# Layer-1 weights of an attention kernel made by columns on VectorE ahead of the first softmax

**Profiler page.** The page is one execution under the profiler, slowest core; times in us unless marked ns, Lnnn a source line. Parts: engine busy times, 40 slices in busy tenths (PEclk is TensorE's granted clock), DMA queues, the critical chain, the costliest instruction groups (busy, mean ns, idle before and its releaser), DMA issues.

```text
span 142.5 us, 5597 instructions; the slowest of 8 cores (139.1 to 142.5 us)
## 1 busy us (share of the span) xinstructions
PE 120.2 (84%) x1547; PEld 67.3 (47%) x1547; DVE 126.5 (89%) x672; ACT 88.9 (62%) x236; POOL 75.9 (53%) x160
## 2 busy tenths in 40 slices
PE   4779893939999999999999599899999999676150
PEld 1335462526555555555565365556656555232010
DVE  1599997997899999899999969999998999899994
ACT  0173853906868677676859577868594959551071
POOL 7599999898998933242425160424251506050560
PEclk9999999996999999999999999999999999985555
DMA  4999999999999998867667585667600000000000
GB/s 76 249 289 300 294 356 326 347 331 337 177 220 420 334 328 236 268 166 301 199 266 234 233 248 221 212 255 230 253 0 7 2 5 0 7 0 0 0 7 18
DMA packets 3821, 27.61 MB, mean 194 GB/s; under 512 B 624, under 2 KB 880, under 8 KB 2080
## 3 DMA queue, kind: packets, MB, share of 16 engines
q1 hardware_dynamic: 3648, 27.22, 59.7%
q10 hardware_dynamic: 144, 0.04, 0.1%
HBM read 27.13 MB, written 0.13 MB: 191 GB/s over the span
## 4 chain that ended last, share of the span: by engine, by line
PE 64%; DVE 22%; issue 7%; DMA 3%; DVEq 1%; ACT 1%; ACTq 0%
PE ps L454 28%; PE ps L466 17%; DVE we L541 15%; PE ps_b L508 11%; PE ps_b L491 7%; DVE junk L592 5%; DMA par<-params 3%; DVE w_sb L553 1%; DVE nmax L576 1%; ACT pr L380 1%; DVE sc L572 1%; PE ps L508 0%; DVEq L585 0%; DVE ps_b L534 0%; DVEq L591 0%
## 5 line engine op out<-in xcount | busy, mean ns | idle before, releaser
L592 DVE SCALAR_TENSOR_TENSOR junk<-ring,ps_b 128x200 f32<-128x200 f32 x242 | 88.0, 424 | 2.8 <-PE ps_b L508 2.4
L454 PE MATMUL ps<-ring,we 128*64 128x200 f32 x512 | 54.5, 356 | 1.6 <-DVE we L541 1.4
L361 ACT ACTIVATE h<-ps,bias 128x200 f32<-128x200 f32 x128 | 45.3, 432 | 5.6 <-PE ps L454 4.8
L454 PEld LDWEIGHTS ps<-ring,we 128*64 128x64 f32 x512 | 36.8, 144 | 15.3 <-issue 10.5
L466 PE MATMUL ps<-h,par 64*64 64x400 f32 x256 | 34.8, 522 | 4.0 <-ACT h L371 2.3
L371 ACT ACTIVATE h<-ps,par 128x400 f32<-128x400 f32 x64 | 34.6, 600 | 2.0 <-PE ps L466 2.0
L302 POOL TENSOR_SCALAR high<-pr,par 128x201 bf16<-128x201 f32 x16 | 7.1, 443 | 49.7 <-DVE pr L579 49.6
L508 PE MATMUL ps_b<-parts,sel 64*64 64x201 bf16 x492 | 25.6, 268 | 7.3 <-DVE junk L592 4.7
L292 POOL TENSOR_SCALAR we<-par,w_key 128x144 f32<-128x144 f32 x64 | 31.5, 599 | 0.0
L380 ACT ACTIVATE pr<-sc,nmax 128x200 f32<-128x200 f32 x16 | 7.4, 463 | 31.4 <-DVE nmax L576 31.4
L508 PEld LDWEIGHTS ps_b<-parts,sel 64*64 64x64 bf16 x492 | 12.5, 109 | 30.6 <-issue 30.3
(11 more groups left out here) (33 smaller groups left out, 37.6 us busy)
## 6 DMA issues: line engine op xcount, KB each, us to landing
ring<-keys SPq DMA_DIRECT2D x13, 1600.0 KB, 9.5
ring<-keys SPq DMA_DIRECT2D x4, 800.0 KB, 13.4
ring<-keys SPq DMA_DIRECT2D x4, 400.0 KB, 6.9
mask_sb<-mask SPq DMA_DIRECT2D x4, 121.9 KB
par<-params SPq DMA_DIRECT2D x1, 256.0 KB, 4.0
out<-out_t SPq DMA_DIRECT2D x2, 64.0 KB, 4.6
mask_sb<-mask SPq DMA_DIRECT2D x4, 28.1 KB
par<-params ACTq DMA_DIRECT2D x1, 37.0 KB, 4.2
```

Of the source, the lines that this page charges most:

```text
L361: ins = nc.scalar.activation(h1[:, t % 2, j, u * S:(u + 1) * S], ps_1[k % 2][:, u * S:(u + 1) * S], ACT.Relu, bias=bias1[:, 2 * k + u:2 * ...
L454: mm = pe.matmul(ps_1[k % 2][half * H:(half + 1) * H, u * S:(u + 1) * S], we[:, r, :], ring[:, n % RING, i * S:(i + 1) * S], start=True, s ...
L592: nc.vector.scalar_tensor_tensor(out=junk[:, m % JUNK, :], in0=ring[:, n % RING, i * S:(i + 1) * S], scalar=bank[:, j * SC + S:(j + 1) * S ...
```

**Timings so far.**

- median of 3 runs: 144.0 us (143.18 to 149.35)
- span of the profiled execution: 142.5 us (slowest core; the others from 139.1)
- TensorE busy: 120.2 us, 84%
- VectorE busy: 126.5 us, 89%
- ScalarE busy: 88.9 us, 62%
- GpSimd busy: 75.9 us, 53%
- VectorE, 112 rows of `we` (L541): 21.7 us, 274 ns each
- GpSimd, 64 columns of `we` (L292): 31.5 us, 599 ns each
- VectorE, sums over the keys (L592): 88.0 us

**Reference program.**

```python
q = jnp.broadcast_to(query[:, None, :], keys.shape)            # (2048, 200, 128)
att_input = jnp.concatenate([q, keys, q - keys, q * keys], axis=-1)
h1 = jax.nn.relu(jnp.einsum('bsk,kh->bsh', att_input, W1) + b1) # h: 64
h2 = jax.nn.relu(jnp.einsum('bsh,hg->bsg', h1, W2) + b2)        # g: 64
scores = (jnp.einsum('bsg,go->bso', h2, W3) + b3)[..., 0]
scores = jnp.where(mask == 0, -1e9, scores)
weights = jax.nn.softmax(scores, axis=-1)
output = jnp.einsum('bs,bsd->bd', weights, keys)                # (2048, 128)
```

**Change tried.** VectorE still makes rows 0 to 39 row by row, but rows 40 to 127 by columns: 64 `tensor_scalar` instructions of 128x88 ahead of the first softmax, which read `q_t` and `w_key` in SBUF. There are no rows left for later steps. TensorE waits for all 64 columns (`we_columns`) before row 40, and for GpSimd's (`we_slice`) before row 128. GpSimd's instructions write 128 rows in place of 144, and its slices end at columns 40, 50, 58 and 64 in place of 34, 45, 56 and 64. The last bank of PSUM, where `w_key_ps` lies, is free after row 39 in place of row 111.

```diff
-WE_ROWS = 112
-WE_START = 80
-W3_AFTER = 10
-
-SLICES = (34, 45, 56, 64)
+WE_ROWS = 40
+WE_COLUMNS = 128
+
+SLICES = (40, 50, 58, 64)
...
-                    ins = nc.gpsimd.tensor_scalar(we[:, WE_ROWS:, h], q_t[:, WE_ROWS:], w4[:, h:h + 1], w_key[:, h:h + 1],
+                    ins = nc.gpsimd.tensor_scalar(we[:, WE_COLUMNS:, h], q_t[:, WE_COLUMNS:], w4[:, h:h + 1], w_key[:, h:h + 1],
                                                   ALU.mult, ALU.add)
...
                 if 4 * k < WE_ROWS:
                     pe.wait_ge(we_rows, k + 1)
                 elif 4 * k == WE_ROWS:
+                    pe.wait_ge(we_columns, 1)
+                elif 4 * k == WE_COLUMNS:
                     pe.wait_ge(we_slice, 1)
...
-            for k in range(W3_AFTER):
+            for k in range(WE_ROWS // 4):
                 weights(k)
...
             dve.wait_ge(w1_ready, 2)
-            for k in range(W3_AFTER, WE_START // 4):
-                weights(k)
-
-            later = {3: [(weights, k) for k in range(20, 24)], 4: [(weights, k) for k in range(24, 28)]}
+            for h in range(H):
+                ins = nc.vector.tensor_scalar(we[:, WE_ROWS:WE_COLUMNS, h], q_t[:, WE_ROWS:WE_COLUMNS], w4[:, h:h + 1],
+                                              w_key[:, h:h + 1], ALU.mult, ALU.add)
+            ins.then_inc(we_columns, 1)
...
-                for work, *args in later.get(t, []):
-                    work(*args)
```

More of the change, by code:

```diff
@@ L207, in build_program @@
         we_rows = sem("we_rows")
+        we_columns = sem("we_columns")
         we_slice = sem("we_slice")
```

**Estimate beforehand.** The prediction took VectorE's queue to feed TensorE until about 33 us: the first softmax 11.7 us later, less some 3 us given back, net +8.7 us, so 152.5 us, range 143 to 157.

**Outcome.** Slower: a run takes 6.7% more time than it did.

The changed kernel takes 153.1 us (median of 4 runs, 152.63 to 153.76) against 145.1 us of the kernel before (4 runs, 143.18 to 149.35): a ratio of 1.067, 95% interval 1.058 to 1.075. The profiled execution spans 151.7 us against 142.5 us, 9.2 us more. VectorE is busy for 131.3 us (126.5 before), TensorE for 120.8 us (120.2 before).

A forecast was written before the change was run, and what follows sets the result against it.

The forecast's parts named there:

- Where it acts, and that the shift reaches the end: TensorE is fed by VectorE's queue until about 33 us; a start shifted there should reach the end nearly whole.
- GpSimd paces VectorE's columns: Ahead of the first softmax, 26 of VectorE's columns pair off with GpSimd's at about 0.5 us each, to 28.2 us.
- The evidence: Four VectorE copies of three elements, SBUF to SBUF, took 0.46 us each, about GpSimd's pace; new columns were read as alike.
- The sum: 26 columns paced by GpSimd to 28.2 us, 38 free ones to about 34.5 us; first softmax 11.7 us later.
- the undisturbed price: A VectorE column ahead of the first softmax costs 0.15 to 0.19 us without GpSimd, 10 to 12 us for 64.
- the hold-up by GpSimd: 26 of VectorE's columns ahead of the first softmax take about 0.5 us each beside GpSimd; the other 38 run at 0.16 us.
- 3 us given back: Without rows between first softmaxes, TensorE's 2.2 us wait goes and the 6.7 us step (26.23 to 32.95) shortens some 3 us.
- The other side: VectorE isn't held up: columns end near 25 us, softmax 2 us late, 3 us come back, 143 us; no own chance given.

**Why the number was right and its reason mostly wrong.**

The forecast was 152.5 us, with a chance of 0.68 for slower by over 2%; 153.1 us were measured. The main cause is the amount of VectorE work in front of the first softmax: 64 column instructions take 16.5 us where 40 rows took 7.8 us, and with 2.1 us more for four small copies the softmax begins 10.1 us later, at 32.9 us. TensorE and ScalarE stand still for it (TensorE 12.7 us), and later steps give little of it back. With half of the column instructions left out the kernel took 147.0 us. With GpSimd held back until VectorE had made the four copies it took 150.3 us. With the same 88 rows made row by row in that place it took 152.2 us. The number was met by luck, as errors in its terms nearly cancelled.

- **Where it acts, and that the shift reaches the end: right.** The forecast said that TensorE is fed by VectorE's queue until about 33 us and runs without much idle time afterwards. The step of rows 40 to 47 was 10.8 us late, the last layer-1 step 9.5 us, and the span grew by 9.2 us.
- **GpSimd paces VectorE's columns: wrong, and this is the step that failed.** The forecast took 0.16 us for an undisturbed column and 0.5 us for one beside GpSimd, of which there were to be 26. Undisturbed it is 0.239 us (15.3 us for 64, with GpSimd idle). In the changed kernel, where GpSimd was at work beside the first 11 us of them, it is 0.258 us on average. Where GpSimd was at work beside all columns, it was 0.26 us (64 columns) and 0.27 to 0.29 us (32 columns). GpSimd's share of the 16.5 us is 1.2 us, not 9 us. The price sits in the instruction itself: with 40 elements in place of 88 it was still 0.229 us. One row instruction costs 0.193 us, so 64 columns can't beat 40 rows in that place. The Trainium skill's page VectorE: DVE Perf Modes says in the section on the TRN2 errata that a fixed latency is exposed between Vector instructions that read SBUF, and that many small tiles pay it per tile. The traces agree that most of the price is fixed: 48 elements more cost 0.03 us of 0.26 us. That this latency makes up the fixed part was not tested.
- **The evidence was read for the wrong instructions.** The 0.46 us of a copy of three elements really are GpSimd's doing: without GpSimd at work the four took 0.69 us on every core, with it 1.6 to 4.5 us. The forecast carried this over to the columns, where it doesn't hold, and left out that the copies themselves could get worse: in the changed kernel one of them took 2.47 us. With GpSimd's start put behind the copies the kernel took 150.3 us, 2.9 us less. The Trainium skill's GPSIMD Engine Reference names contention between the two engines in its key points, for VectorE instructions in a two-port mode or with two SBUF inputs. Whether the copies or the columns run in such a mode no run here shows. By the runs the hold-up is more than double the time for the copies, 8% for the columns of the changed kernel, and 10 to 22% for columns that all ran beside GpSimd.
- **The sum: errors that nearly cancelled.** Columns and copies together were forecast to put the softmax at 34.5 us, and it came at 32.9 us: the undisturbed price was 5 us too low over 64 columns, the hold-up by GpSimd nearly 8 us too high, and the growth of the copies by 2.1 us was missing.
- **3 us given back: too much.** The step from rows 40 to 48 did shorten from 6.7 to 5.5 us once no rows stood between the softmaxes, but that is 1.3 us. This error too went against the others: the forecast had the softmax 1.6 us too late and gave back 1.7 us too much. TensorE comes out of its wait at a granted clock of 0.50, the lower of its two levels (1.2 of 2.4 GHz), after standing idle, and the layer-1 group took 2.94 us in place of 1.57 us. With 54 matmuls of zeros in the wait the clock stayed at 1.00 and the next step came 2.0 us earlier, but the kernel took 153.1 us all the same, as TensorE paused for about as long between 43 and 56 us. What causes these pauses, and whether the added matmuls do, wasn't settled.
- **The other side (143 us if VectorE isn't held up)** failed on the same undisturbed price: the columns are hardly held up, and the kernel is 6.7% slower.

**What to carry to other kernels.**

Before work is turned from rows to columns, multiply the number of instructions by their distance between starts, not the elements by a rate: here 64 instructions of 88 elements cost as much as 88 instructions of 64. And ask what stands behind them in the queue: work ahead of the first softmax was paid for the most part (with half of the columns left out it came 7.2 us earlier and the time fell by 6.2 us; with the copies out of GpSimd's way it came 3.0 us earlier and the time fell by 2.9 us). A slow neighbour instruction is evidence for its own form only; its cause has to be tried on the form that is to be added.

**What the runs showed of the hardware that was not expected.**

- A VectorE `tensor_scalar` of fp32 with two per-partition scalars, whose output has a stride of 256 bytes, costs 0.239 us for 88 elements with GpSimd idle, and 0.23 to 0.24 us for 40 elements with GpSimd at work for a part of the time. Whether the scalars or the stride make the fixed part wasn't tried.
- Four copies of 64x3 fp32 elements took 0.69 us with GpSimd idle and 1.6 to 4.5 us beside its column instructions. The duration varies from core to core of one run: with the 88 rows made row by row it is 1.6 or 1.7 us on four cores and 4.0 to 4.5 us on the other four. One copy alone can take as long as several GpSimd instructions (2.47 us in the changed kernel, where GpSimd makes a column every 0.50 us). Beside GpSimd's columns of 144 elements the four took 1.6 to 2.0 us on 15 of 16 cores, beside those of 128 elements on 7 of 32, and 3.6 us or more on the rest. Why wasn't tried.
- The same GpSimd beside 64 columns cost these only 1.2 to 1.6 us in all (15.3 against 16.4 to 16.9 us).
- TensorE pauses of 0.45 to 3.00 us, for which the profile shows no wait, stand at the same instruction on seven of eight cores when matmuls are added to its wait, and 0.6 to 2.8 us at another one when half of the columns are left out. The changed kernel pauses at neither.
